# A transformer block on one core: second norm's scaling on GpSimd, and attention that opens on one batch's queries

## The edit

VectorE no longer scales the second norm, GpSimd does. TensorE multiplies batch 0's queries before it turns the other batches. VectorE rotates batch 0 alone; ScalarE copies batches 1 to 3 out of PSUM, and GpSimd rotates each copy after it has built groups 4, 7 and 10. The bias is added after groups 12 to 15 instead of 4 to 7. The last addition of the shared expert's output comes after batch 0's statistics.

```diff
--- before.py
+++ after.py
@@ -170,6 +170,7 @@
         v_tok = c_rows[:].rearrange("p k (g c) -> p (k g) c", c=2 * G * HD)
         swapped = u[:].rearrange("p k (t d) -> p (k t) d", d=DM)
         q_cos = drive[:].rearrange("p k (t d) -> p (k t) d", d=DM)
+        q_raw = routed
 
 
         stack = gu_w[:, 2:4].rearrange("p e c (m g r) -> p (e c) m g r", g=G, r=ROWS)
@@ -261,6 +262,7 @@
         angle_done, trig_done, trig_ready = sem("angle_done"), sem("trig_done"), sem("trig_ready")
         kv_done, kv_copied = sem("kv_done"), sem("kv_copied")
         k_rotated, q_done, q_rotated = sem("k_rotated"), sem("q_done"), sem("q_rotated")
+        q_copied = sem("q_copied")
         pads_set, built = sem("pads_set"), sem("built")
         stack_turned, turnedT_ready = sem("stack_turned"), sem("turnedT_ready")
         rows_done, max_done, shift_done = sem("rows_done"), sem("max_done"), sem("shift_done")
@@ -630,10 +632,13 @@
                 ins.then_inc(q_done, 1)
 
             turn_xn(1, 0)
-            for b in range(NB):
-                if b + 1 < NB:
-                    turn_xn(1, b + 1)
-                queries(b)
+            queries(0)
+            turn_xn(1, 1)
+            turn_xn(1, 2)
+            queries(1)
+            turn_xn(1, 3)
+            queries(2)
+            queries(3)
 
 
             def turn_stack(i, k):
@@ -653,7 +658,7 @@
                         pe.wait_ge(turnedT_ready, i + 1)
                     wait_from_one(pe, max_done, 2 * i + g // 2 - 1)
                     if isinstance(i, int) and i == 0 and g == 2:
-                        pe.wait_ge(q_rotated, NB)
+                        pe.wait_ge(q_copied, NB - 1)
                 ins = mm(ps[:, ROW_BANKS[g], j * L:(j + 1) * L], rowsT[rows_of(g, SPLIT), k, j * P:(j + 1) * P],
                          keysT[rows_of(g, SPLIT), k, :], start=True, stop=True, tile_position=(g * ROWS, 0),
                          skip_group_check=True)
@@ -942,12 +947,23 @@
                 copy_hT(s)
 
             nc.scalar.preload_act_table_set("natural_log_exp_and_others")
-            for b in range(NB):
-                norm_rstd(1, b)
-                if b == 1:
-                    copy_xnT(1, 0)
-            for b in range(1, NB):
-                copy_xnT(1, b)
+            def copy_q(b):
+                act.wait_ge(q_done, b + 1)
+                act.wait_ge(x2_done, b + 1)
+                nc.scalar.copy(q_raw[:, 2 * b:2 * b + 2, :].rearrange("p t d -> p (t d)"), ps[:, 4 + b, :]) \
+                    .then_inc(q_copied, 1)
+
+            norm_rstd(1, 0)
+            norm_rstd(1, 1)
+            copy_xnT(1, 0)
+            norm_rstd(1, 2)
+            norm_rstd(1, 3)
+            copy_xnT(1, 1)
+            copy_xnT(1, 2)
+            copy_q(1)
+            copy_xnT(1, 3)
+            copy_q(2)
+            copy_q(3)
 
             def copy_turnedT(i, k):
                 act.wait_ge(stack_turned, i + 1)
@@ -1267,7 +1283,7 @@
                 if s + 2 < NS:
                     copy_xgT(s + 2)
             copy_yo(NS - 1)
-            for j in range(4):
+            def add_shared(j):
                 dve.wait_ge(shared_down, j + 1)
                 pair = x_tok[:, 2 * j:2 * j + 2, :].rearrange("p t d -> p (t d)")
                 vec.tensor_tensor(pair, pair, ps[:, 4 + j % 2, :], ALU.add).then_inc(shared_added, 1)
@@ -1285,20 +1301,20 @@
                 own.then_wait(ins)
                 add_rotated(vec, q_cos, swapped, 0, b).then_inc(q_rotated, 1)
 
+            for j in range(3):
+                add_shared(j)
             for b in range(NB):
                 dve.wait_ge(gathered[b], 16)
+                dve.wait_ge(shared_added, b + 1)
                 tiles = slice(2 * b, 2 * b + 2)
                 vec.tensor_tensor(x_tok[:, tiles, :], x_tok[:, tiles, :], routed[:, tiles, :], ALU.add) \
                    .then_inc(x2_done, 1)
                 dve.wait_ge(x2_done, b + 1)
                 batch_stats(b)
-                if b >= 1:
-                    normalise(1, b - 1)
+                if b == 0:
+                    add_shared(3)
             dve.wait_ge(k_rotated, NB)
-            normalise(1, NB - 1)
             rotate_queries(0)
-            for b in range(1, NB):
-                rotate_queries(b)
 
             def row_maxima(i, k, pair):
                 dve.wait_ge(rows_done, 2 * i + pair + 1)
@@ -1497,6 +1513,30 @@
             pl.memset(stack[:, :, 2:4, :, SPLIT:SPLIT + 2], 1.0)
             pl.memset(v_ones[:, :, :, :, HD:HD + 1], 1.0)
 
+            for b in range(NB):
+                pool.wait_ge(ln_rstd, NB + b + 1)
+                for t in (2 * b, 2 * b + 1):
+                    ins = pl.tensor_scalar(xn[:, t, :], x_tok[:, t, :], mean_var[:, t, 0:1], rstd[:, t:t + 1],
+                                           ALU.subtract, ALU.mult)
+                ins.then_inc(xn_done, 1)
+
+            def rotate_copied(b):
+
+                pool.wait_ge(q_copied, b)
+                tiles = slice(2 * b, 2 * b + 2)
+                queries = q_raw[:, tiles]
+                own.then_wait(rotate(pl, queries, swapped[:, tiles], tiles))
+                by_head = queries.rearrange("p t (h c) -> p t h c", c=HD)
+                own.then_wait(pl.tensor_tensor(by_head, by_head,
+                                               cos8[:, tiles].unsqueeze(2).to_broadcast([P, 2, NH, HD]), ALU.mult))
+                own.then_wait(add_rotated(pl, q_raw, swapped, 0, b))
+
+            def add_bias(b):
+                tiles = slice(2 * b, 2 * b + 2)
+                pl.tensor_tensor(x_tok[:, tiles], x_tok[:, tiles],
+                                 out_b[:].unsqueeze(1).to_broadcast([P, 2, DM]), ALU.add) \
+                  .then_inc(bias_added, 1)
+
 
             def build_group(i, k):
                 wait_from_one(pool, query_turned, i + 1 - SLOTS)
@@ -1528,16 +1568,14 @@
                 build_group(i, i % SLOTS)
                 if i >= 3:
                     copy_values(i - 3, (i - 3) % 2)
-            pool.wait_ge(q_rotated, NB)
-            for i in range(SLOTS, 2 * SLOTS):
+            for i in range(SLOTS, 4 * SLOTS):
                 build_group(i, i % SLOTS)
                 copy_values(i - 3, (i - 3) % 2)
-
-                tiles = slice(2 * (i - SLOTS), 2 * (i - SLOTS) + 2)
-                pl.tensor_tensor(x_tok[:, tiles], x_tok[:, tiles],
-                                 out_b[:].unsqueeze(1).to_broadcast([P, 2, DM]), ALU.add) \
-                  .then_inc(bias_added, 1)
-            with nc.gpsimd.Fori(2, NG // SLOTS) as m:
+                if i < 3 * SLOTS and (i - SLOTS) % 3 == 0 and (i - SLOTS) // 3 < NB - 1:
+                    rotate_copied((i - SLOTS) // 3 + 1)
+                if i >= 3 * SLOTS:
+                    add_bias(i - 3 * SLOTS)
+            with nc.gpsimd.Fori(4, NG // SLOTS) as m:
                 for k in range(SLOTS):
                     build_group(SLOTS * m + k, k)
                     copy_values(SLOTS * m + k - 3, (k - 3) % 2)
```

## What the kernel has to compute

```python
x = x + state_space(ctx, layernorm(x))
x = x + experts(layernorm(x))
# third step
n = layernorm(x)
q = rope((n @ Wq).reshape(b, 256, 32, 8), pos)
k, v = split(ctx @ Wkv)
k = rope(k.reshape(b, 256, 32, 8), pos)
w = softmax(einsum('bqhd,bkhd->bhqk', q, k) / sqrt(8))
x = x + einsum('bhqk,bkhd->bqhd', w, v).reshape(b, 256, 256) @ Wout + bout
x = x + low_rank_experts(layernorm(x))
```

## The kernel as it stood

| what | us |
|---|---|
| time, median of 3 runs (lowest, highest) | 438.05 (436.28, 438.26) |
| profiled execution: its time, its span | 436.26, 434.4 |
| busy in the span: PE, DVE, POOL, ACT | 355.4, 304.8, 213.1, 201.4 |
| window 276 to 300: PE, POOL busy (of 24.00) | 23.29, 15.39 |
| window 300 to 340: PE, POOL busy (of 40.00) | 38.75, 21.04 |
| granted clock of PE in 246 to 250, 256 to 260, 262 to 274, 276 to 278 | 0.50, 1.00, 0.50, 1.00 (share of full) |

### One profiled run, no edit

The page is one execution under the profiler, slowest core; times in us unless marked ns, Lnnn a source line. Parts: engine busy times, 40 slices in busy tenths (PEclk is TensorE's granted clock), DMA queues, the critical chain, the costliest instruction groups (busy, mean ns, idle before and its releaser), DMA issues.

```text
span 434.4 us, 6842 instructions
## 1 busy us (share of the span) xinstructions
PE 355.4 (82%) x2092; PEld 199.5 (46%) x2092; DVE 304.8 (70%) x517; ACT 201.4 (46%) x331; POOL 213.1 (49%) x338
## 2 busy tenths in 40 slices
PE   4083387858778898899999489999999999899997
PEld 1021132322333433356657365555556555465477
DVE  1949999999999766334333888688888888417445
ACT  1765333343433063122221224788888888734111
POOL 0101789988888103788764064765555554210000
PEclk9778587998969999999999795899999999989999
DMA  7995233433441002342112400000000000000002
GB/s 221 371 355 149 97 127 114 143 101 106 134 145 49 0 2 97 85 86 61 60 38 90 141 0 0 5 1 2 0 0 0 0 0 2 2 2 1 0 26 72
DMA packets 18682, 31.32 MB, mean 72 GB/s; under 512 B 3869, under 2 KB 11781, under 8 KB 18661
## 3 DMA queue, kind: packets, MB, share of 16 engines
q1 hardware_dynamic: 17221, 27.12, 19.1%
q0 software_dynamic: 1440, 3.93, 3.3%
HBM read 26.85 MB, written 4.19 MB: 71 GB/s over the span
## 4 chain that ended last, share of the span: by engine, by line
PE 58%; DVE 26%; issue 9%; ACT 3%; DMA 2%; POOL 1%; SPq 1%; DVEq 0%
PE ps L692 8%; PE ps L572 6%; PE ps L657 5%; DVE state L1109 4%; PE ps L645 4%; PE ps L678 4%; DVE state L1125 4%; PE ps L668 3%; PE ps L780 3%; PE ps L804 3%; PE ps L590 3%; PE ps L526 3%; DVE ps L1102 2%; DVE state L1120 2%; PE ps L444 2%
## 5 line engine op out<-in xcount | busy, mean ns | idle before, releaser
L1305 DVE TENSOR_REDUCE row_max<-ps 128x4 f32<-128x1024 f32 x64 | 78.0, 1222 | 22.4 <-PE ps L657 22.4
L879 ACT ACTIVATE decay<-delta,neg_a 128x1020 f32<-128x1020 f32 x24 | 27.5, 1146 | 47.6 <-DVE state L1109 29.9
L657 PE MATMUL ps<-turnedT 24*128 24x256 f32 x256 | 41.3, 366 | 1.9 <-DVE row_max L1305 0.7
L1429 POOL TENSOR_TENSOR rot<-state,c_rows 128x1024 f32<-128x1024 f32 x15 | 35.1, 2358 | 8.9 <-DVE state L1120 6.7
L433 PE MATMUL ps<-bc,ident 96*128 96x512 bf16 x32 | 11.4, 441 | 33.9 <-DVE state L1109 23.5
L1429 POOL TENSOR_TENSOR read<-state,c_rows 128x1024 f32<-128x1024 f32 x16 | 37.3, 2353 | 1.5 <-DVE state L1109 1.0
L678 PE MATMUL ps<-queryT,turnedT 26*128 26x256 f32 x256 | 33.2, 336 | 4.4 <-ACT drive L966 1.3
L444 PE MATMUL ps<-rot,consts 128*128 128x512 f32 x64 | 35.9, 714 | 0.7 <-POOL rot L1429 0.7
L1109 DVE TENSOR_TENSOR_SCAN state<-decay,ps 128x1024 f32<-128x1024 f32 x16 | 35.6, 2270 | 0.0
L966 ACT ACTIVATE state<-ps 128x1024 f32<-128x1024 f32 x32 | 32.8, 1024 | 4.9 <-PE ps L678 3.7
L966 ACT ACTIVATE drive<-ps 128x1024 f32<-128x1024 f32 x32 | 32.8, 1025 | 4.5 <-PE ps L678 3.5
(11 more groups left out here) (219 smaller groups left out, 819.5 us busy)
## 6 DMA issues: line engine op xcount, KB each, us to landing
c_rows<-bc_saved_rows SPq DMA_DIRECT2D x16, 512.0 KB, 3.7
gu_w<-in_gu_w SPq DMA_DIRECT2D x9, 512.0 KB, 9.1
drive<-bc_saved_rows SPq DMA_DIRECT2D x8, 512.0 KB, 4.4
down_w<-in_down_w SPq DMA_DIRECT2D x9, 256.0 KB, 9.3
x_tok<-in_x SPq DMA_DIRECT2D x1, 1024.0 KB, 7.8
scaled_rows<-decay SPq DMA_DIRECT2D x4, 256.0 KB, 2.2
read<-routed_rows SPq DMA_DIRECT2D x4, 256.0 KB, 3.7
out<-x_tok SPq DMA_DIRECT2D x8, 128.0 KB, 1.7
```

The costliest lines, as they stand in the source:

```text
L657: ins = mm(ps[:, ROW_BANKS[g], j * L:(j + 1) * L], rowsT[rows_of(g, SPLIT), k, j * P:(j + 1) * P], keysT[rows_of(g, SPLIT), k, :], start=T ...
L879: nc.scalar.activation(into[:, :, 1:], delta[:, et, :].rearrange("p (b l) -> p b l", b=NB)[:, :, 1:], ACT.Exp, scale=neg_a[:, et, bass.ds( ...
L1305: vec.tensor_reduce(row_max[:, k % 2, :, 2 * pair:2 * pair + 2].rearrange("p j g -> p g j"), ps[:, ROW_BANKS[2 * pair]:ROW_BANKS[2 * pair] ...
L1429: pl.tensor_tensor(products[k][:, et, :], state[:, et, :], c_rows[:, k, :], ALU.mult) \
```

## Measured

Run time went up by 0.91%.

The changed kernel took 441.23 us (median of 4 runs, 441.02 to 443.49) against 437.28 us (median of 4, 436.28 to 438.26) for the kernel before. The ratio is 1.0091, with a 95% interval of 1.0067 to 1.0115: slower, by about 4.0 us (0.0091 x 437.28). The profiled execution took 441.27 us, with a span of 439.2 us against 434.4.

What follows compares the result with a forecast made beforehand. The prediction took waits through VectorE and the query products to bound the opening, and TensorE to bound attention. From 438.05 us, less 1.8 for the opening, plus 4.2 for late builds, it forecast 440.4 us, range 435.0 to 444.0.

Steps and rivals of the forecast that it cites:

- the lateness: In attention, after groups 7 and 10: a rotation on GpSimd makes the next group's build late by 2.1 us each time.
- TensorE had no idle time from which to win this back: In attention: TensorE, busy 38.75 of 40 us, cannot recover the time lost to late builds.
- group 4's rotation hides while the pipeline fills: Early attention: the rotation GpSimd does after group 4 should cost nothing; no time was added for it.
- the moved bias additions fit: Attention, groups 12 to 15: the bias additions moved there should fit; no time was added for them.
- The opening: Before attention: first row maxima at about 257.9 instead of 259.67, a gain of 1.8 us; batch 0's query products some 2 us earlier.
- The stalls: In attention: the late builds behind the rotations after groups 7 and 10, together +4.2 us.
- GpSimd's spare time after group 10: In attention, no bias there in the old order: 1.27 + 0.53 = 1.8 us spare for a rotation of 3.9 us.
- a fall of TensorE's clock at a stall: At a stall, a fall to 0.50 would make the time worse; not counted in the sum.
- The other side that the prediction named: Opening: denser TensorE work spares much of the 0.50 stretch from 262 to 274, some 4 us; time near 436; faster: 0.23.

## Afterwards

### Why the time came out as forecast, and which term of the sum was off

**The main cause.** Inside attention, a whole rotation on GpSimd is longer than the time GpSimd has to spare in a turn (from one group's transposes to the next group's), and the next group's operands come late. The prediction priced a rotation at 3.9 us (sine products 0.63 twice, 1.27 and 1.27) and the lateness at 2.1 us after group 7 and again after group 10. The changed kernel's rotations took 3.93 us, and the turns ahead of groups 8 and 11 were 2.26 us longer each (5.85 and 5.84 us where the kernel before had 3.59 and 3.58). With the same rotations cut in pieces of at most 1.3 us, one to a turn, the kernel took 437.3 us in place of 441.23, at a ratio to the kernel before of 1.0007 in place of 1.0091: by the ratios about 3.7 us, all of the loss that can be measured. With the rotations left on VectorE the ratio was 0.9992. TensorE had no idle time from which to win this back, as forecast: the kernel was 6.64 us behind at group 11 and still 6.33 at the last group.

**Two paths at group 8.** GpSimd worked on the rotation and the build without a wait until 289.03, so group 8 could not have been turned before that. But the rotation delayed TensorE by a second path too: its cosine product held up VectorE's write of the shift, TensorE waited 0.97 us for that, its clock fell to 0.50, and it came to group 8 at 289.09. The chain that ended last takes this second path at group 8 and goes through the rotation at group 11; with the scaling back on VectorE it goes through the rotation both times. Both paths come from the rotation in one piece, and cutting it took away both; what the late build of group 8 would have cost alone was not measured.

**That group 4's rotation hides while the pipeline fills, and that the moved bias additions fit: right.** The rotation after group 4 was done at 270.5 us and the build of group 5 behind it at 272.5, while TensorE turned that group at 274.17. The turns with the bias additions took 3.59 to 3.64 us.

**The opening: off in size.** The forecast gave it 1.8 us, with the first row maxima at 257.9 and batch 0's query products some 2 us earlier. The row maxima came at 260.03 and the products at 247.13. Counted from the issue of the transfer of the experts' rows ahead of it, which in this execution was 1.0 us later than in the kernel before, the opening gained 0.67 us. Moving the fourth addition of the shared expert's output behind batch 0's statistics gave 1.23 us, a gain that the forecast did not name; what follows lost 0.56. The step that failed was the silent assumption that GpSimd scales about as fast as VectorE: it took 1.60 and 1.64 us for the two tiles of batch 0, 3.2 us ahead of the first query product, where VectorE took 0.70 for both. With the scaling given back to VectorE and all else left, the same stretch took 21.04 us in place of 23.28, and the kernel 439.44 us (ratio 1.0047 in place of 1.0091). Against the kernel before the opening then gained 2.9 us. So a gain of the forecast size was there to be had from the moved addition, the new order of the products and the rotations off VectorE, and the scaling on GpSimd spent most of it. How much of the time came back is less sure: the two ratios' intervals just overlap, and TensorE's stretch at 0.50 was shorter as well.

**The sum.** The forecast was 438.05 - 1.8 + 4.2 = 440.4 us, and 441.23 was measured. The stalls were 4.5 in place of 4.2, the opening 0.67 in place of 1.8; both errors go the same way, and with them the forecast of +2.4 us becomes +3.8, where +4.0 was measured. The stalls were forecast too short in part because GpSimd's spare time after group 10 was taken as 1.8 us: in the kernel before, the build of group 11 ended at 293.92, 1.65 us ahead of its transposes at 295.57. The prediction said that a fall of TensorE's clock at a stall would make it worse and left it out. It did fall to 0.50 after the first stall, from about 286.3 to 289.7 us, but hardly beyond the late build: that ended at 289.03, and TensorE, at half its clock, came to group 8 at 289.09. At the second stall it stayed at 1.00.

**What stays open.** The spans of the two profiled executions differ also by things that partly cancel: 1.0 us before the change acts, 1.6 us because the stretch at 0.50 that begins near 262 ended at 279.5 and not at 275.2, and -1.5 us behind attention, where the clock of the kernel before was at 0.83 for ten us. The kernel with the rotations in pieces had the long stretch too, and still matched the kernel before in time; no run was made to tell what sets the length of that stretch.

**The other side that the prediction named**, a denser opening that spares most of the stretch at 0.50, did not happen in the changed kernel: its stretch ran from 262.4 to 279.5 us (before: 261.6 to 275.2). With the scaling on VectorE it was shorter, 262.8 to 273.1.

### What to carry to other kernels

Work moved to an engine that feeds a pipeline in order must be measured against its spare time in one turn, not against its idle share: GpSimd was busy for only half of the time, yet 3.9 us in one piece cost 2.3 us each time, and the same work in pieces of 1.3 us cost nothing that could be measured. Take the price of moved work from a row of the same form on the engine that gets it, since one scaling cost 0.35 us a tile on VectorE and 1.2 to 1.6 on GpSimd. And split a change of several parts before judging it: here one part spent what another gained.

### What the runs showed of the hardware that was not expected

GpSimd's form of the scaling, with a mean and a factor for each partition, took 1.21 to 1.65 us for 128x256; in the kernel before, another scaling of GpSimd's over 128x256, with one factor for each partition and a constant, took 0.48. Whether the second operand or the operation makes the difference was not tried.

```profile
L1519 POOL TENSOR_SCALAR delta<-x_tok,mean_var,rstd x8: 1213/1216/1654, 242.0 to 251.7; 128x256 f32<-128x256 f32 x8
```

```profile
L1455 POOL TENSOR_SCALAR decay<-delta,score x8: 477/478/478, 167.7 to 170.8; 128x256 f32<-128x256 f32 x8
```

These lines are of the view by source line, of the changed kernel and of the kernel before (ns shortest, median and longest, first and last start).

GpSimd's long instructions also held up a short one of VectorE. The first instruction that writes the shift, 128x8 values between two tiles in SBUF, takes 0.17 us in the median; beside the rotations it took 1.28 us, from 284.48 until 285.76, while GpSimd's product with the cosines ran from 284.46 to 285.73. TensorE then waited 0.97 and 1.06 us for the shift in the turns of the two rotations. The Trainium skill, "SBUF — State Buffer", section "Who interferes with whom", says that a `tensor_scalar` of VectorE can take the port pair that it shares with GpSimd, and that whichever of the two issues first keeps the pair for its whole instruction while the other is blocked; the trace agrees, with 1.28 us in place of 0.17. Beside the late builds this wait added at most 0.1 us here: group 8's build ended 0.06 us before TensorE began on it, and TensorE waited another 1.16 us for group 11's. With the rotations in pieces the longest of these instructions between 280 and 305 took 0.28 us.
